# A projection placed between state update and inner products, and query and beta-k loads spread over all steps of a recurrence

### What does this kernel compute?

```python
def step(carry, xs):                      # one chunk of tokens
    W_t, W_avg = carry
    i, Ki, Qi, Vi, Bi = xs
    T = jnp.tril(Bi @ KiT, k=-1)
    Ui = jnp.linalg.inv(eyeC + T) @ (Vi - Bi @ W_t)
    W_new = W_t + KiT @ Ui
    ...
    O_i = Qi @ W_avg * a + Qi @ W_t * c + T_mat * (Qi @ KiT) @ Ui
    return (W_new, W_avg_new), O_i
...
o = o * jax.lax.rsqrt(jnp.mean(o * o, axis=-1, keepdims=True) + 1e-06) * rms_w
h = h + (o.reshape(B, L, Dm) @ Wout.T + bout)
h = h + ffn(layernorm(h))                 # top-2 router, 8 experts and a shared one
```

### What was edited?

The projection of the last step's output goes from the end of a step to the place between `grow` and `inside`. The beta-k and query buffers become three instead of two, and in place of 12 transfers in one step out of four, each step issues three of them (one of beta times keys, two of queries), for the group of four steps that comes next; the group before the first step is still loaded at once.

```diff
-            nk = pair_of("nk", [P, GROUP, HQ, P])
-            qq = pair_of("qq", [P, GROUP, HQ, P])
+            nk = [sb(ctx, f"nk{i}", [P, GROUP, HQ, P]) for i in range(RING)]
+            qq = [sb(ctx, f"qq{i}", [P, GROUP, HQ, P]) for i in range(RING)]
...
-                    def load_kq(n):
-                        if n >= 2:
-                            sp.wait_ge(S["o_summed"], TILES * (n - 1))
-                        i = n % 2
-                        for f in range(4):
-                            sp.dma_start(nk[i][C * f:C * f + DH], kT_dram[n // TILES, n % TILES, f * DH:(f + 1) * DH]).then_inc(s_nk[i], 16)
-                        for f in range(4):
-                            for half in range(2):
-                                sp.dma_start(qq[i][C * f + DH * half:C * f + DH * half + DH],
-                                             qT_dram[n // TILES, n % TILES, f * DH:(f + 1) * DH]).then_inc(s_qq[i], 16)
+                    def load_kq(n, f):
+                        i = n % RING
+                        if n >= RING and f == 0:
+                            sp.wait_ge(S["o_summed"], TILES * (n - RING + 1))
+                        sp.dma_start(nk[i][C * f:C * f + DH], kT_dram[n // TILES, n % TILES, f * DH:(f + 1) * DH]).then_inc(s_nk[i], 16)
+                        for half in range(2):
+                            sp.dma_start(qq[i][C * f + DH * half:C * f + DH * half + DH],
+                                         qT_dram[n // TILES, n % TILES, f * DH:(f + 1) * DH]).then_inc(s_qq[i], 16)
...
                         if s == 0:
-                            sp.wait_ge(s_zeroed, 2)
-                            load_kq(0)
-                        if s % TILES == TILES - 1 and s + 1 < NT:
-                            load_kq(s // TILES + 1)
+                            sp.wait_ge(s_zeroed, RING)
+                            for f in range(4):
+                                load_kq(0, f)
+                        if s // TILES + 1 < NT // TILES:
+                            load_kq(s // TILES + 1, s % TILES)
...
                         if s < NT:
                             grow(s)
+                        if 1 <= s <= NT:
+                            project(s - 1)
+                        if s < NT:
                             inside(s)
                         if 2 <= s < NT + 2:
                             turn_xn(s - 2)
-                        if 1 <= s <= NT:
-                            project(s - 1)
```

More of the change, by code:

```diff
@@ L737, in build @@
             s_rec = [sem(ctx, f"b_record_loaded{i}") for i in range(RING)]
-            s_qq, s_nk, s_xn_out, s_xnT_out = (
-                [sem(ctx, f"b_{n}{i}") for i in range(2)] for n in ("q_loaded", "k_loaded", "xn_stored", "xnT_stored"))
+            s_qq, s_nk = ([sem(ctx, f"b_{n}{i}") for i in range(RING)] for n in ("q_loaded", "k_loaded"))
+            s_xn_out, s_xnT_out = ([sem(ctx, f"b_{n}{i}") for i in range(2)] for n in ("xn_stored", "xnT_stored"))
             S = {n: sem(ctx, "b_" + n) for n in (
@@ L790, in _ @@
                         if s == 0:
-                            sp.wait_ge(s_zeroed, 2)
-                            load_kq(0)
-                        if s % TILES == TILES - 1 and s + 1 < NT:
-                            load_kq(s // TILES + 1)
+                            sp.wait_ge(s_zeroed, RING)
[3 more added lines that the diff above has]
+                            load_kq(s // TILES + 1, s % TILES)
                 @block.gpsimd
                 def _(pool):
-                    for i in range(2):
+                    for i in range(RING):
                         pool.memset(nk[i][:], 0.0).then_inc(s_zeroed, 1)
@@ L803, in _ @@
                         for b in range(GROUP):
-                            pool.wait_ge(s_qq[n % 2], 16 * 8 * (n // 2 + 1))
-                            pool.tensor_tensor(qq[n % 2][:, b], qq[n % 2][:, b],
+                            pool.wait_ge(s_qq[n % RING], 16 * 8 * (n // RING + 1))
+                            pool.tensor_tensor(qq[n % RING][:, b], qq[n % RING][:, b],
                                                table("q_scale")[:, t * P:(t + 1) * P].unsqueeze(1).to_broadcast([P, HQ, P]),
@@ L814, in read_k @@
                         n4 = s // TILES
-                        pe.wait_ge(s_nk[n4 % 2], 16 * 4 * (n4 // 2 + 1))
+                        pe.wait_ge(s_nk[n4 % RING], 16 * 4 * (n4 // RING + 1))
                         pe.wait_ge(S["state_ready"], 2 * states(s - 1))
@@ L821, in read_k @@
                             for b in range(GROUP):
-                                ins = pe.matmul(p_rf[lane(b), n * 4 * DH:(n + 1) * 4 * DH], nk[n4 % 2][:, b, n, tok],
+                                ins = pe.matmul(p_rf[lane(b), n * 4 * DH:(n + 1) * 4 * DH], nk[n4 % RING][:, b, n, tok],
                                                 state[s % 2][:, b, n, :], start=(n == 0), stop=True, skip_group_check=True)
@@ L848, in read_q @@
                             for b in range(GROUP):
-                                pe.matmul(p_o[lane(b), n * 4 * DH:(n + 1) * 4 * DH], qq[n4 % 2][:, b, n, tok],
+                                pe.matmul(p_o[lane(b), n * 4 * DH:(n + 1) * 4 * DH], qq[n4 % RING][:, b, n, tok],
                                           state[s % 2][:, b, n, :], start=(n == 0), stop=False, skip_group_check=True)
```

### Where does the old version spend its time?

How to read it: one execution, slowest core, us unless ns; L and a number is a source line. 1 busy time by engine, 2 the same in 40 slices (tenths; PEclk the granted TensorE clock), 3 DMA queues, 4 the chain that set the end, 5 groups by cost and what they waited for, 6 DMA issues and landing times. The chain is left out here.

```text
span 1602.1 us, 39283 instructions
## 1 busy us (share of the span) xinstructions
PE 1233.6 (77%) x16670; PEld 851.0 (53%) x16670; DVE 752.2 (47%) x1737; ACT 421.5 (26%) x841; POOL 327.0 (20%) x309
## 2 busy tenths in 40 slices
PE   4546655665665077876787787899999999999997
PEld 2325344444434066765676676455556666666664
DVE  4228999999999246743344444311121111111111
ACT  3205345434444011111111111333112222222221
POOL 3684011000000021011011100466002222222222
PEclk9658778777787555556655565899999999999999
DMA  7323546545445765255525521885212222222222
GB/s 283 98 57 117 151 101 168 151 105 156 143 126 138 198 149 134 93 138 131 131 93 132 131 93 39 324 327 156 67 40 47 45 46 47 47 44 46 47 47 30
DMA packets 165675, 184.74 MB, mean 115 GB/s; under 512 B 80613, under 2 KB 140933, under 8 KB 160641
## 3 DMA queue, kind: packets, MB, share of 16 engines
q1 hardware_dynamic: 131216, 149.68, 33.0%
q0 software_dynamic: 16368, 19.96, 7.2%
q10 hardware_dynamic: 17920, 12.59, 3.0%
HBM read 102.18 MB, written 86.26 MB: 118 GB/s over the span
## 5 line engine op out<-in xcount | busy, mean ns | idle before, releaser
L1417 DVE TENSOR_TENSOR hid_all<-p_s,silu 128x512 f32<-128x512 f32 x103 | 71.2, 692 | 379.2 <-PE p_s L1268 249.8
L1467 POOL DMA_INDIRECT out_h<-y_sb,x_in x71 | 110.8, 1560 | 360.7 <-DVE y_sb L1429 342.8
L1325 ACT ACTIVATE silu<-p_m 128x512 f32<-128x512 f32 x103 | 61.5, 597 | 327.4 <-PE p_m L1261 223.4
L468 PE MATMUL p_g<-kqM,kT 32*32 32x128 f32 x2048 | 64.7, 363 | 93.3 <-DVE sT L678 41.7
L1283 PE MATMUL p_y<-wo,hid_all 128*128 x568 | 134.4, 379 | 0.8 <-ACT hid_all L1342 0.8
L1261 PE MATMUL p_m<-wi,xT_c 128*128 x284 | 133.5, 592 | 0.5 <-ACT xT_c L1338 0.5
L1268 PE MATMUL p_s<-ws,xT_c 128*128 x284 | 133.6, 593 | 0.0
L172 DVE TENSOR_TENSOR xt<-xt,prod 128x62 f32<-128x62 f32 (+15 forms) x248 | 130.8, 527 | 4.3
L169 DVE TENSOR_TENSOR prod<-nx,xt 128x62 f32<-128x62 f32 (+15 forms) x248 | 130.0, 524 | 2.6
L599 DVE SCALAR_TENSOR_TENSOR cv<-raw,conv_sb,cv 128x512 f32<-128x512 f32 x144 | 111.4, 778 | 14.9 <-ACT raw L510 14.1
L405 PE MATMUL p_p<-xT,wqkv_sb 128*128 128x512 f32 x192 | 102.6, 691 | 12.3 <-ACT xT L504 12.3
(11 more groups left out here) (141 smaller groups left out, 1968.2 us busy)
## 6 DMA issues: line engine op xcount, KB each, us to landing
record<-step_records_dram SPq DMA_DIRECT2D x32, 896.0 KB, 5.1
slots_in_dram<-h SPq DMA_DIRECT2D x9, 1040.0 KB, 10.0
x_in<-slots_in_dram SPq DMA_DIRECT2D x71, 130.0 KB, 2.1
step_records_dram<-kk SPq DMA_DIRECT2D x32, 256.0 KB
chunk_gram_dram<-ng SPq DMA_DIRECT2D x32, 256.0 KB, 3.2
nx<-chunk_gram_dram SPq DMA_DIRECT2D x8, 1024.0 KB, 5.1
xt<-in_const SPq DMA_DIRECT2D x8, 1024.0 KB, 7.9
step_records_dram<-sT SPq DMA_DIRECT2D x32, 256.0 KB
```

The source lines that it names most:

```text
L468: ins = pe.matmul(p_g[c * C:(c + 1) * C, g % 4, t % 2, g // 4, :], kT[r, g // 4, tok], kqM[r, g // 4, :, :, tok].rearrange("p w e i -> p ( ...
L1417: dve.tensor_tensor(dst, p_s[n % 2][:], silu[n % 2][:], ALU.mult).then_inc(S["hid_ready"], 1)
L1467: pool.indirect_dma_start(token_rows, bass.IndirectOffsetOnAxis(x_in[s % X_IN][:, D:D + 1].bitcast(U32), 0), y_sb[s % 2][:], None, compute ...
```

### How long did it take before?

| | before |
|---|---|
| median of 3 runs | 1603.05 us (1602.33 to 1607.56) |
| the profiled execution's own time | 1603.86 us |
| its span in the trace | 1602.1 us |
| mean granted TensorE clock, share of full | 0.789 |
| granted clock, 600 to 1000 us, by stretches of 100 us | 0.59, 0.60, 0.57, 0.59 |
| PE busy (matmul), whole span | 1233.6 us, 77% |
| PE busy in 700 to 800 us | 77.5 us |
| DVE, ACT and POOL busy in 700 to 800 us | 39.9, 15.0, 4.2 us |
| DMA in 700 to 800 us | 138 GB/s, mean busy share of 16 engines 0.54 |

### What was expected?

The prediction took TensorE to bound the recurrence; 32 us less from spread loads and 20 us more from the moved projection made 12 us less, about 1591 us, 8 in 10 within 1562 to 1620.

### Faster or slower?

The kernel now needs 3.5% more time.

| | before | after |
|---|---|---|
| median | 1602.92 us (8 runs, 1601.04 to 1607.56) | 1658.88 us (8 runs, 1657.07 to 1666.11) |
| ratio, with its 95% interval | | 1.0349 (1.0331 to 1.0366) |
| the profiled execution's own time and its span | 1603.86 and 1602.1 us | 1659.7 and 1657.9 us |
| mean granted TensorE clock, whole span | 0.789 | 0.754 |
| granted clock, 600 to 1000 us | 0.59 | 0.50 |

The changed kernel is 56 us slower, and all of it lies in the recurrence: its last projection starts 57 us later. Two views of the trace after answer to the rows of before. The first is the timeline of TensorE over one step without a stall (start us, us, engine, line, operation, count, [idle before <- what ended it]).

What follows compares the result with a forecast made beforehand.

Steps and rivals of the forecast that it cites:

- TensorE sets the pace: In the recurrence TensorE works nearly without a gap, at close to half clock, stopped longest by issue time no semaphore explains.
- The term for the moved projection, "about 20 us": Between `inside` and the normalized output, `read_q` waits 0.6 to 0.8 us a step; 19 to 25 us over 31 steps.
- Two thirds of the stall go: Of at most 50 us of TensorE stall behind seven bulk loads in the recurrence, spreading them saves 32 us.
- The strongest way to the other side: In the recurrence the stall goes by bytes, spreading saves nothing, the moved projection costs 22: 1625 us; slower by over 0.3%: 0.27.

### Why was the prediction wrong?

The forecast was 1591 us, by two terms: 32 us saved by the spread loads, 20 us lost by the moved projection. Measured were 1658.88 us, because the first term has the wrong sign and the second is too small. The main cause of the slowdown is the moved projection: made alone it cost 33 us (1633.06 us, ratio 1.0199, 1.0174 to 1.0225). A step without a stall became 0.95 us longer by it, most of that behind the inner products, where TensorE now waits. Spreading the loads, made alone, cost another 18 us (1618.39 us, 1.0121, 1.0094 to 1.0148), where 32 us were to be saved: of the 68 us between forecast and result that is the larger miss.

**"TensorE sets the pace" was right, and so was the place of the loss.** The prediction held that the projection had filled the 2 us between the end of the inner products and the normalized output, and that nothing was waiting in the place it moved to. Here is a step of the kernel before without a stall and at half clock throughout (timeline of TensorE; start us, us):

```profile
873.47 1.91 PE L887 MATMUL p_turn<-wout_sb,oT 128*128 128x256 f32 x4
875.31 1.08 PE L822 MATMUL p_r<-state,nk 128*32 128x64 f32 x32
876.16 1.08 PE L849 MATMUL p_o<-state,qq 128*32 128x64 f32 x32
...
880.58 1.99 PE L860 MATMUL p_w<-u,record 32*128 32x64 f32 x32
882.50 1.90 PE L870 MATMUL p_o<-u,record 32*32 32x16 f32 x128
884.33 0.69 PE L896 MATMUL p_r<-cst,xn 128*128 128x128 f32 x2
884.81 1.49 PE L887 MATMUL p_turn<-wout_sb,oT 128*128 128x256 f32 x3
```

It lasts 11.34 us. With the projection moved alone, a step without a stall at the same clock lasts 12.29 us (833.28 to 845.57). Here are its projection, inner products, turn of x, `read_k` and `read_q`, with ScalarE's copy of the turned x and VectorE's head norm:

```profile
833.28 2.08 PE L887 MATMUL p_turn<-wout_sb,oT 128*128 128x256 f32 x4
835.29 1.91 PE L870 MATMUL p_o<-u,record 32*32 32x16 f32 x128
837.12 0.69 PE L896 MATMUL p_r<-cst,xn 128*128 128x128 f32 x2
...
837.85 0.37 ACT L972 COPY xnT<-p_r 128x256 f32<-128x256 f32 x1 [0.20 <-PE p_r L896]
...
838.36 1.08 PE L822 MATMUL p_r<-state,nk 128*32 128x64 f32 x32 [0.55 <-ACT xnT L972]
...
838.76 0.42 DVE L1043 TENSOR_TENSOR o_n<-p_o,o_scale 128x256 f32<-128x256 f32 x1
839.24 1.08 PE L849 MATMUL p_o<-state,qq 128*32 128x64 f32 x32
...
845.57 2.07 PE L887 MATMUL p_turn<-wout_sb,oT 128*128 128x256 f32 x4
```

From the turn of x to `read_q` it takes 2.12 us. Before, these two and `read_k` took 1.33 us without the projection between them (0.48 from the turn to the projection, 0.85 from `read_k` to `read_q`). That is 0.79 us more. Another 0.17 us goes because the inner products start 2.01 us after the projection, where `read_k` started 1.84 us after it. The whole difference is 0.95 us; over 31 steps this is an estimate of 29 us, beside 33 measured (28 to 36 by the interval of the ratio).

**The term for the moved projection, "about 20 us", was right in kind and too small in size.** The prediction reckoned with the head norm alone, for which `read_q` was to wait 0.6 to 0.8 us a step, 19 to 25 us in all; 0.79 us is the upper end of that. It put at nothing what the projection costs in its new place, which is the 0.17 us, some 5 us in all; why it costs that is open. The remaining 4 us are within the noise. The prediction also left out a second wait: `read_k` writes the PSUM tile that the turned x is copied from, and so waits for the copy, which ScalarE begins when the turn has ended and ends at 838.22. This wait shows as 15.5 us in the list of waits, but it adds little: `read_q` starts at 839.24, just behind the head norm, which is ready at 839.18. By this timeline the two waits hide each other, and each alone would hold the step up about as long. No run took one of them away by itself. The projection used to cover both.

**"Two thirds of the stall go" was the step that failed.** That the stall comes from loads is shown: with six of the eight bulk loads left out, the kernel before took 1563.02 us, 37 us less, and the mean step fell from 13.9 to 11.8 us. That is some 6 us for each load, near the 7.1 us that the prediction had taken from a step of 17.9 us with a bulk load and one of 10.8 us without; its price for a load was about right (the longer step had a second gap, of 1.37 us, beside the one of 6.07 us that it named). GpSimd's scaling of the queries was left out with the loads, but it did not make that gap: in the step of 17.9 us it began at 802.84, and the gap had ended at 799.17. Wrong was the share to be saved, two thirds, for which the prediction gave no row. It is not a stall that shrinks faster than the load. Spread over the steps, the same bytes cost 2.6 us a step (14.4 against 11.8) where in bulk they cost 2.1. With the loads spread alone the record's median time to landing went from 4.8 to 6.2 us, `apply` stalled 28 times (22 before), and the issue time, TensorE's stalls that no semaphore explains, rose from 92 to 108 us. Another 4.9 us went into one wait of `read_q` for the scaled queries in the first group. Why small pieces cost more than the bulk load is not shown. The strongest way to the other side that the prediction named, stalls by bytes and the move left over, 1625 us, came nearest; the measured time lies beyond it because the spread loads cost time instead of none, and the move cost 33 us in place of 22.

That the late thing is TensorE's instructions is inferred, not shown by a run of its own. It fits a row of the profile and a rhythm. The page after lists instruction transfers among the DMA queues (queue, kind: packets, MB, share of 16 engines):

```profile
q8 instruction: 135, 2.21, 0.6%
```

2.21 MB in 135 packets is 16.4 KB each. And in four successive steps of the kernel before, the gap in `apply` moves by 16 matmuls, whatever was loading:

```profile
602.31 1.03 PE L835 MATMUL p_u<-rho,record 32*32 32x16 f32 x58 [3.58 <-issue]
...
614.17 0.53 PE L835 MATMUL p_u<-rho,record 32*32 32x16 f32 x42 [0.82 <-issue]
...
618.21 1.25 PE L870 MATMUL p_o<-u,record 32*32 32x16 f32 x77 [0.34 <-issue]
...
630.12 0.55 PE L835 MATMUL p_u<-rho,record 32*32 32x16 f32 x26 [5.28 <-issue]
...
636.24 1.04 PE L870 MATMUL p_o<-u,record 32*32 32x16 f32 x61 [1.96 <-issue]
...
646.61 0.34 PE L835 MATMUL p_u<-rho,record 32*32 32x16 f32 x10 [1.22 <-issue]
```

From the gap at 614.17 on, TensorE runs 127, 253, 127 and 253 matmuls from one gap to the next, each with a weight load. So the gaps are tied to places in the program; how long they last goes with the loads, 5.28 us in the step behind a bulk load. The Trainium skill's page "Runtime: NRT & Kernel Launch" (section "Instruction fetch mechanics") says that an engine's instructions are refilled in blocks of 16 KiB, 256 instructions, by a DMA queue of its own. The trace agrees with the size of the packets, and 127 matmuls with their weight loads are 254 instructions. The Trainium skill calls the cost of a block's end mostly hidden there; if these gaps are block ends, they contradict that.

**The clock was not in the prediction, and how much it cost is left open.** Moving the projection took the granted clock from 0.59 to 0.50, and TensorE's matmul time rose by 26 us. Issue time fell by 24 us in the same kernel, from 92 to 68; that the two nearly cancel may be chance or not, no run shows it. Three kernels got the clock back, and by its ratio to the kernel before none of them was faster than the changed kernel. With one more matmul of 128x256 a step behind the turn of x the clock was 0.56 and the time 1655.66 us: the other matmuls took 373 us in place of 396, but the added ones took 31.8. With the same matmul behind the projection they were 0.59 and 1668.54 us, with 361 us and 31.4 us of matmuls. With the turn of x put beside the projection and nothing added they were 0.55 and 1664.29 us: the matmuls took 17 us less, and the waits for the copy and the head norm 15.5 us more. So the higher clock won time in the matmuls of all three; what a kernel with this clock and without the filler or the longer waits would gain was not measured. With the loads spread alone the clock was 0.61, above that of before, and the kernel slower. The stall-free steps above, both at half clock, give 29 of the 33 us without it.

### What carries over to other kernels?

Before a piece of work is moved, ask which latency it was covering, and follow every wait that then comes to light, reuse of a PSUM tile as well as the data itself: the engine here was busy on both sides, yet in one place the projection covered a latency of 2 us and in the other none. A bulk load with a long stall behind it is no proof that the same bytes in small pieces are free; measure first what a step costs without them (11.8 us here), then what they add in bulk (2.1 us a step) and in small pieces (2.6 us).

### What did the runs show of the hardware that was not expected?

TensorE without a gap for a whole step (11.34 of 11.34 us busy) was at half clock (1.2 of 2.4 GHz) all the same. A window of the kernel before and one of the kernel with the turn beside the projection (PE and PEld busy us, granted clock behind POOL's column):

```profile
873.47:884.81 11.34, 11.34 (x365) 9.79 (x365) 5.53 (x19) 2.00 (x7) 0.00 (x0) 0.50 0.33 108
```

```profile
600.00:1000.00 400.00, 292.95 (x9170) 245.78 (x9171) 162.08 (x533) 50.63 (x153) 25.48 (x24) 0.55 0.43 106
```

In the second, TensorE is busy 73% of the time with a clock of 0.55; the changed kernel, 77% busy in the same stretch, was granted 0.50. (Busy time itself is shorter at the higher clock.) What differs is the order alone: in the second kernel the turn of x and the projection, both on the full array, stand back to back, and the inner products behind them take 1.43 us in place of 1.91. But the step of the kernel before in the first window, which begins with its projection at 873.47, right behind a turn of x (872.99), stayed at half clock from end to end. So this order does not bring the higher clock every time, and what decides is not shown.
